# Four-layer graph network in split fp32: own rows turned by TensorE from two rounded parts instead of from their sum

**Profile.** How to read it: one execution, slowest core, us unless ns; L and a number is a source line. 1 busy time by engine, 2 the same in 40 slices (tenths; PEclk the granted TensorE clock), 3 DMA queues, 4 the chain that set the end, 5 groups by cost and what they waited for, 6 DMA issues and landing times.

```text
span 1081.2 us, 13272 instructions
## 1 busy us (share of the span) xinstructions
PE 1030.7 (95%) x4624; PEld 834.7 (77%) x4624; DVE 866.6 (80%) x1127; ACT 736.2 (68%) x1059; POOL 55.3 (5%) x46
## 2 busy tenths in 40 slices
PE   1499999999999999999999999999999999999997
PEld 1378787888888777687777778888888888888886
DVE  5777887997757888755779889859876988599997
ACT  3778479764545785745567777758766876597774
POOL 0111112010000000000000000000000000000000
PEclk9999999999999999999999999999999999999999
DMA  9999999967565996744658898978997999789994
GB/s 382 422 421 420 421 417 397 351 230 262 209 228 196 350 341 238 273 152 155 228 201 301 321 358 335 361 269 314 361 366 272 348 369 380 273 309 381 344 349 173
DMA packets 47441, 337.25 MB, mean 312 GB/s; under 512 B 5392, under 2 KB 5648, under 8 KB 6928
## 3 DMA queue, kind: packets, MB, share of 16 engines
q1 hardware_dynamic: 47376, 336.42, 81.6%
HBM read 334.30 MB, written 2.10 MB: 311 GB/s over the span
## 4 chain that ended last, share of the span: by engine, by line
PE 88%; DMA 7%; ACT 2%; DVE 2%; issue 1%; SPq 0%; ACTq 0%; DVEq 0%
PE acc L1229 50%; PE acc L1258 25%; DMA raw<-a_rows 4%; PE E L1125 3%; DMA raw<-a_cols 2%; PE acc L1188 1%; PE E L1148 1%; PE E L1145 1%; PE E L1238 1%; PE E L1252 1%; DMA held<-a_rows 1%; DVE rpart L1075 1%; PE acc L1210 1%; PE E L1110 1%; PE E L1152 1%
## 5 line engine op out<-in xcount | busy, mean ns | idle before, releaser
L1061 DVE TENSOR_TENSOR a_low<-raw,a_high 128x1024 fp32r<-128x1024 f32 x530 | 617.6, 1218 | 128.4 <-PE acc L1258 67.2
L757 ACT CAST a_high<-raw 128x1024 fp32r<-128x1024 f32 x402 | 401.9, 1055 | 149.0 <-DMA raw<-a_rows 62.3
L1229 PE MATMUL acc<-a_high,h_high 128*128 128x512 f32 x1252 | 396.6, 398 | 21.5 <-DVE h_low L932 20.1
L1229 PE MATMUL acc<-a_high,h_low 128*128 128x512 f32 x1252 | 389.3, 392 | 0.0
L1258 PE MATMUL acc<-a_low,h_high 128*128 128x512 f32 x1236 | 332.0, 392 | 1.0 <-DVE a_low L1061 1.0
L1229 PEld LDWEIGHTS acc<-a_high,h_high 128*128 128x128 f32 x1252 | 232.3, 189 | 74.7 <-DVE h_low L932 20.6
L1229 PEld LDWEIGHTS acc<-a_high,h_low 128*128 128x128 f32 x1252 | 233.3, 188 | 49.0
L1258 PEld LDWEIGHTS acc<-a_low,h_high 128*128 128x128 f32 x1236 | 231.0, 188 | 51.8 <-DVE a_low L1061 2.9
L755 ACT ACTIVATE a_high<-raw 128x1024 fp32r<-128x1024 f32 x128 | 134.5, 1055 | 51.1 <-issue 27.1
L602 POOL TENSOR_TENSOR rstd<-veps,mhalf 128x8 f32<-128x8 f32 x12 | 27.2, 2266 | 750.7 <-DVE veps L784 750.7
L743 ACT ACTIVATE raw<-raw 128x1024 f32<-128x1024 f32 x38 | 39.9, 1052 | 26.6 <-DMA raw<-a_cols 26.6
(11 more groups left out here) (116 smaller groups left out, 557.6 us busy)
## 6 DMA issues: line engine op xcount, KB each, us to landing
raw<-a_rows SPq DMA_DIRECT2D x201, 1024.0 KB, 6.6
raw<-a_cols SPq DMA_DIRECT2D x91, 1024.0 KB, 6.2
held<-a_rows SPq DMA_DIRECT2D x15, 1024.0 KB, 12.1
held<-a_cols SPq DMA_DIRECT2D x9, 1024.0 KB, 16.3
x<-x_in SPq DMA_DIRECT2D x4, 512.0 KB, 14.0
out<-x SPq DMA_DIRECT2D x3, 512.0 KB, 7.5
par<-params SPq DMA_DIRECT2D x1, 707.5 KB, 14.0
out<-x SPq DMA_DIRECT2D x2, 256.0 KB, 2.0
```

The costliest lines, as they stand in the source:

```text
L757: nc.scalar.copy(target, source).then_inc(act_half, 1)
L1061: nc.vector.tensor_tensor(a_low[:, h % LOW, :], new[:, bass.ts(jb, GC)], a_high[:, h % HIGH, :].bitcast(F32), ALU.subtract).then_inc(dve_h ...
L1229: last = nc.tensor.matmul(acc[:, r.bank, bass.ts(c, BANK)], part[:, b, :], a_high[:, (JB * s + jb) % HIGH, bass.ts(c, BANK)], start=unit = ...
```

**Timings so far.**

| what | value |
|---|---|
| median of three runs | 1083.24 us |
| the profiled execution: its own time, its span | 1083.03 us, 1081.2 us |
| TensorE busy, share of span | 1030.7 us, 95% |
| VectorE busy | 866.6 us, 80% |
| ScalarE busy | 736.2 us, 68% |
| chain that ended last, by engine | PE 88%, DMA 7%, ACT 2%, DVE 2% |
| granted TensorE clock, mean | 0.996 |
| the addition in `own` (L815) | 8 times, 1.22 us each |
| turns by L1110 | 8 times 8 transposes, 382.3 to 550.4 us and 995.6 to 1064.6 us |

**Task.**

```
h = relu(layernorm(x)); x += D^-1/2 (A + I) D^-1/2 h W0^T + b0        # first layer
h = relu(layernorm(x)); msg = relu((A h) Wm^T + bm)
                        x += gru(msg, h)                              # second: h itself is the state
h = relu(layernorm(x)); x += (A/rowdeg) h Win + (A^T/coldeg) h Wout   # third
h = relu(layernorm(x)); A' = a A + (1-a) I
                        x += relu((A'/rowdeg') h W3^T + b3)           # fourth: (1-a) h is the own term
```

**Patch.**

`own` is gone, with its semaphore. `turn_self` waits for the two parts of the group and multiplies each block of `h_high` and of `h_low`, as weights, with the rounded identity, both into the same place of the bank: sixteen matmuls where there were eight transposes. Their place in TensorE's program is as before, as is that of `add_own` in VectorE's.

```diff
-OWN_AT = {L1: 0, L3: -1}
-LAST_OWN_AT = (-4, -3, -1)
+LAST_OWN_AT = (-3, -1)
...
-            def own(e):
-                layer = LAYER[e.p] % 2
-                dve.wait_ge(h_ready, NORM_OF[LAYER[e.p], e.g] + 1)
-                wait(dve, self_turned, before(e, SELF))
-                wait(dve, mixed, CH * before(e, (L1,)))
-                if e.p == L3:
-                    wait(dve, projected, before(e, (L0, L2, L2T)))
-                nc.vector.tensor_tensor(blocks(hsT if e.p == L3 else upd), group(h_high[layer], e.g).bitcast(F32),
-                                        group(h_low[layer], e.g).bitcast(F32), ALU.add).then_inc(own_ready, 1)
...
             def turn_self(e):
                 pe.wait_ge(rows_saved, NG)
-                pe.wait_ge(own_ready, before(e, SELF) + 1)
+                pe.wait_ge(h_ready, NORM_OF[LAYER[e.p], e.g] + 1)
...
-                source = hsT if e.p == L3 else upd
+                high, low = group(h_high[LAYER[e.p] % 2], e.g), group(h_low[LAYER[e.p] % 2], e.g)
                 for b in range(GB):
-                    last = nc.tensor.transpose(bank(2 + b // CB)[:, bass.ts(b % CB, P)], source[:, bass.ts(b, P)],
-                                               ident[:, :])
+                    turned = bank(2 + b // CB)[:, bass.ts(b % CB, P)]
+                    nc.tensor.matmul(turned, high[:, b, :], ident_r[:, :], start=True, stop=False)
+                    last = nc.tensor.matmul(turned, low[:, b, :], ident_r[:, :], start=False, stop=True)
                 last.then_inc(self_turned, 1)
```

More of the change, by code:

```diff
@@ L482, in build_gnn @@
         bias_added = sem("bias_added")
-        own_ready = sem("own_ready")
         self_turned = sem("self_turned")
@@ L1000, in epilogue @@
             def epilogue(e, at):
-                if e.p in SELF and at == (LAST_OWN_AT[0] if e.run is LAST_RUN else OWN_AT[e.p]):
-                    own(e)
-                if e.p == L3 and at == (LAST_OWN_AT[2] if e.run is LAST_RUN else ADD_OWN_AT[e.run.has_partial]):
+                if e.p == L3 and at == (LAST_OWN_AT[1] if e.run is LAST_RUN else ADD_OWN_AT[e.run.has_partial]):
                     add_own(e)
@@ L1162, in epilogue @@
             def epilogue(e, at):
-                if e.p in SELF and at == (LAST_OWN_AT[1] if e.run is LAST_RUN else TURN_AT[e.p]):
+                if e.p in SELF and at == (LAST_OWN_AT[0] if e.run is LAST_RUN else TURN_AT[e.p]):
                     turn_self(e)
```

**Estimate beforehand.** The prediction took TensorE to set the pace, with VectorE in slack. From 1083.2 us it added 7.4 us for eight turns and took off 0.3 us for shorter waits: 1090.3 us, range 1087.8 to 1092.3.

**Effect.** New time over old: 1.0065, so slower.

The changed kernel takes 1089.76 us (median of four runs, 1089.45 to 1091.5) against 1083.05 us for the kernel before on the same chip: ratio 1.0065, 95% interval 1.0053 to 1.0077, that is 6.7 us or 0.65% slower. Its profiled execution took 1089.95 us, with a span of 1088.2 us, 6.9 us more than the span before.

A forecast was written before the change was run, and what follows sets the result against it.

The forecast's parts named there:

- TensorE is the bound where the change acts: TensorE holds 88% of the chain that ended last and waited 1.0 us in three waits for VectorE's low parts.
- no wait ahead of it could absorb more work: At the eight turns TensorE resumes with parts that are ready, so no wait absorbs the added 7.4 us.
- at most a few tenths of a microsecond: VectorE's eight removed additions, 9.7 us together, are worth at most what TensorE waits near them.
- 0.3 us off the sum: Taken off for TensorE's waits that VectorE's earlier work may shorten: 0.3 us.
- 16 x 0.113 = 1.8 us: Price of a new turn on TensorE instead of 0.87 us: 0.93 us more, 7.4 us for eight turns.
- the first layer's products with the rounded identity: Two products in the first layer's own term, 0.452 us alone, 0.58 us start to next: about 0.115 us for each such matmul.
- strongest way to no slowdown: Sixteen rounded matmuls go at their columns' 0.057 us, a turn stays near 0.9 us, time 1083 us; chance within 0.2%: 0.07.
- the opposite miss: Weight loads in full between a turn's matmuls would give more than 1095 us; no chance of its own given.

**Why the change made the kernel slower, and what the prediction had of it.**

The main cause: each of the eight turns now has sixteen matmuls on TensorE instead of eight transposes, each with 128 columns of weights of its own, and TensorE sets the pace of this kernel. In the traces a turn grew by 0.94 us, eight turns by 7.5 us. The kernel took 1089.76 us against 1083.05 us, 6.7 us more (ratio 1.0065, interval 1.0053 to 1.0077).

- **What bounds the kernel here.** The prediction held that TensorE is the bound where the change acts and that no wait ahead of it could absorb more work. That was right: from the first turn to the last, TensorE has one wait of more than 0.2 us in the trace before, 1.9 us for ScalarE at 622 us. Between the turns the traces before and after keep step to 0.3 us apart from a stretch of low clock, which each of them has in another place, and 0.4 us of that wait.
- **What the removed additions are worth.** VectorE lost eight additions of 1.22 us, 9.7 us of work. The prediction gave them at most a few tenths of a microsecond and took 0.3 us off the sum. With the additions put back beside the new turns the kernel took 1089.92 us, ratio 1.0065 again (1.0048 to 1.0082), so they were worth nothing that can be measured. The engine had slack and began its additions 2.7 us or more ahead of the turn, for 1.22 us of work. No run supports the 0.3 us; it is a small term, inside the noise of the runs.
- **What a turn costs.** The prediction priced the new turn at 16 x 0.113 = 1.8 us against 0.87, 0.93 us more, from the pace of three other places of the kernel: the transposes, the projections and the first layer's products with the rounded identity. Measured: 0.94 us more. One of the three was read too low: it was put at 0.115 us, but the rows named for it give 0.58 - 0.45 = 0.13 us. The price rests on the other two, 0.109 and 0.111 us. The sum came out at 7.1 us above before, measured were 6.7 us. The 0.4 us between them is smaller than the spread of the runs and is left open.
- **Why that price, and no other.** The prediction's strongest way to no slowdown was a pace of 0.057 us, that of the columns alone. It fell. With the low part's matmuls left out, eight in the new form, the kernel was back at 1082.97 us (ratio 0.9998, 0.9989 to 1.0008), and a turn took 0.84 us against 0.79 for eight transposes. With the old transposes made twice, addition included, it took 1089.11 us (ratio 1.0055, 1.0034 to 1.0076), and a turn took 1.66 us: the count alone makes 0.87 of the 0.94 us, and the new form the remaining 0.07. The same 2048 columns sent in four matmuls needed 0.93 us instead of 1.73. And sixteen matmuls with 64 columns of weights ran 0.06 us apart, while sixteen with 64 columns sent stayed at 0.11 us. So the load of 128 columns of weights sets the pace of a run of such matmuls. The prediction measured that pace rightly but did not name its cause. It only called full weight loads between the matmuls the opposite miss (the load's record lasts 0.19 us); their records overlap, and the pace is 0.11 us.

The Trainium skill, page "TensorE: Matmul & The Clock Gate", section "LDWEIGHTS (loading the stationary operand)", says that a load takes its number of columns divided by 1.2, in ns: an estimate of 107 ns for 128 columns and 53 ns for 64. The traces agree for 128 columns, with 0.109 to 0.114 us from one matmul to the next. For 64 columns of weights they only set a bound, 0.058 to 0.064 us, since the 128 columns that each of these matmuls sent need 0.057 us themselves. The same page, section "Back-to-back issue gap", gives a sustained spacing of about 81 ns for 128 columns; by that, sixteen would take 1.3 us, an estimate. Here, in rounded fp32, they took 1.73 us, and the measurement decides.

**What to carry to other kernels.**

Before work is moved from an engine with slack to the one that sets the pace, price what lands there and treat what is freed as worth nothing until a wait shows otherwise: here 9.7 us of VectorE bought no time and 64 more matmuls cost 6.7 us. For matmuls that send 128 columns or fewer with 128 columns of weights, count the loads of weights, not the columns sent, and count a load also where the same weights come twice in a row; the price of one is found in any run of small matmuls of the same kernel, read from start to start. Where another engine has slack, adding two parts there is cheaper than sending both through TensorE as weights.

**What the runs showed of the hardware beyond the prediction.**

- With 128 columns of weights a matmul of a run takes 0.11 us whether it sends 64 or 128 columns, and 0.23 us at 512; with 64 columns of weights and 128 sent it takes 0.06 us. These four fit the larger of two costs, that of the load of the weights and that of the columns sent. A transpose of fp32 data and a product of rounded fp32 data with the identity have nearly the same pace, 0.109 and 0.111 us.
- Weights that repeat are loaded again at the full price: sixteen transposes of eight blocks, each block twice in a row, take 1.66 us, eight take 0.79 us.
- Each of the eight traces has 6.8 or 10.2 us at a granted clock of half (1.2 GHz) before its last few us, in stretches of 3.4 or 6.8 us that are not always in the same place. The wait of TensorE for ScalarE near 625 us does not decide alone whether one follows: after 1.9 us before the change one did, after 1.5 us in the changed kernel none, and after 2.0 us none where the low part was left out, but one with 64 columns sent. A stretch of 3.4 us near 180 or 625 us cost 1.6 us, a quarter of this change's effect; of one near 84 us, with the low part left out, about 0.9 of 1.6 us was won back by 126 us. So a single trace of each kernel has to be compared stretch by stretch before its span is believed.
